# Last row tile in a group of its own, woven with the pair ahead of it, in a two-layer adjacency kernel

## The chip, the cores and the metric

One core of one Trainium2 chip runs the whole kernel. The metric is the device time of one execution in microseconds; the time of the kernel before is the median of three executions. The profile records one further execution instruction by instruction.

## What is computed

The reference takes x (4096 x 256), a 0/1 adjacency matrix adj (4096 x 4096), two 256 x 256 weights and a bias. Each of two layers is a residual step with a layer norm:

```
x = layernorm(x + (A @ (x @ W0 + b)) / deg)            # A = adj != 0, deg = column sums of A
XW = mobius_matvec(W1, x)                              # rows scaled by tanh(|mx|/|x| * artanh|x|) / |mx|
gamma = max(2 / (1 - |XW|^2), 1e-15)
two_mean = (adj @ (gamma * XW)) / clamp(adj @ (gamma - 1))
a_mean = two_mean / (1 + sqrt(max(1 - |two_mean|^2, eps)))
m = mobius_scalar_mul(rowsum(adj), a_mean)             # tanh(r * artanh|a|) * a/|a|
x = layernorm(x + expmap0(relu(logmap0(m))))
```

What matters here is the second layer. For each row of the output it needs the row of adj @ (gamma * XW), 256 numbers with some columns of sums beside them, then the length of that row and the length of its positive (or negative) part, a square root, a logarithm (artanh), a tanh, one factor per row, the residual and the layer norm over 256 columns.

## The kernel before

The 4096 rows are 32 row tiles of 128, named t or T - 1 for the last one; four tiles make a block, and there are eight blocks. `adj` is streamed from memory in chunks of 1 MB, 64 for layer one and 64 for layer two. The SP engine issues these loads into three buffers (`raw`); ScalarE (ACT) converts a chunk into one of three ring buffers (`convert`, L303); TensorE (PE) multiplies it. In layer two each product is made of a low and a high part of the features (`low`, `high`) that are summed in PSUM. For the last two blocks the chunks lie by tile, two chunks to one row tile, so the tiles come ready one after another (`chunk1_by_tile`). The very last tile (`last_tile`, L511 and L514) does its 32 low products first, signals `low_done`, and then 32 high products into another bank.

The rest of layer two is done on vectors of one number per row, in groups of row tiles given by `SECOND`: eight, eight, four, four, two, two, two, two tiles. For a group:

- ACT copies each tile's PSUM result to `sums` (`store_sums`, L359), in the place in its program that a loop over m gives: after the conversion of chunk m, and for tile t at m two above the tile's last chunk. The vector work's ACT parts (`rectify`, L364, a Relu of the tile times a sign, then `function` with Ln, then `function` with Tanh, L286; each followed by `warm`, L281, which loads the table of the other function) stand at m four above the last chunk of the group's last tile.
- VectorE (DVE) squares the positive part and the negative part of each tile with a sum over the columns (`positive_square` L805, `negative_square` L810), makes the signs and the inverse of the denominator (`squares`, or `signs_of_last` L966 to L982 for the last group), the squared length and the two arguments of square roots, asks POOL for the roots (`power`, L232, with semaphores pow_arg and pow_done), and then evaluates a series (`series`, L819 to L826) for small arguments. `mapping` (L881 to L912) makes the argument of Ln from the roots, asks ACT, makes the argument of Tanh, asks ACT, and ends with `factor`.
- `mapped` or, for the last group, `last_pair`: residual of each tile (`residual1`, L916), `bn_stats` and `bn_aggr` for the norm's moments, the variance, a power on POOL (`rstd`); then `last_norm` (L955) normalises each tile on DVE and counts `rows_out`.

`link(ins)` makes DVE's next instruction wait for ins; `begin(ins)` only marks ins, and a later `wait_ge(step, ...)` waits for it. `ask_power` and `ask_function` are separate semaphore increments that follow a link. SP stores the output by blocks of four tiles when rows_out allows (L197), and the last block in three pieces (L201): tiles 28 and 29, tile 30, tile 31.

The last group is (30, 32). Ahead of the last products it does the squares of tile 30 and `signs_of_last`; after them `squares_of_last` adds the high part to `sums` (L992), squares tile 31 and goes on.

Of the kernel before, what the change touches and what calls it, by code (L numbers as in the profile page):

```python
# [7 lines left out]
F = 256  # L8
T = N // P
C = 4  # L10
# [36 lines left out]
SECOND = [(0, 8), (8, 16), (16, 20), (20, 24), (24, 26), (26, 28), (28, 30), (30, 32)]  # L47


def adj_resnorm(nc, x, x_cols, adj_cols, adj_tail, w0, bias, w1, out):  # L50
# [3 lines left out]
    with ExitStack() as ctx:  # L54
# [80 lines left out]
        signs_ready = sem("signs_ready")  # L135
        rectified = sem("rectified")
# [7 lines left out]

        def parts_of(g):
            first, end = SECOND[g]
            if g < len(SECOND) - 1:
                return [slice(first, end)]
            return [slice(first, end - 1), slice(end - 1, end)]
# [8 lines left out]
        def _(sp):  # L158
# [40 lines left out]
            for part in parts_of(len(SECOND) - 2) + parts_of(len(SECOND) - 1):  # L199
                sp.wait_ge(rows_out, part.stop)  # L200
                sp.dma_start(out_rows[Q - 1, :, (part.start % C) * F:((part.stop - 1) % C + 1) * F],  # L201
                             nodes[:, part, :].rearrange("p c f -> p (c f)")).then_inc(out_stored, 16)
            sp.wait_ge(out_stored, 16 * (Q - 1 + 3))

        @block.gpsimd
        def _(pool):
# [59 lines left out]
            for g in range(len(SECOND)):  # L266
                at = slice(*SECOND[g])
                power(triple_roots[:, 0:2, at], triple[:, 0:2, at], halves[:, 0:2, at])
                power(triple_roots[:, 2, at], triple[:, 2, at], halves[:, 2, at])
                for part in parts_of(g):  # L270
                    power(one["rstd"][:, part], one["variance"][:, part], exponents[:, 0, part])

        @block.scalar
        def _(act):
# [131 lines left out]
            for m in range(Q, CHUNKS + 4):  # L406
                if m < CHUNKS:
                    convert(CHUNKS + m)
                for g, (first, end) in enumerate(SECOND):
                    at = slice(first, end)  # L410
                    if m == end_of_tile(end - 1) + 4:
                        rectify(g)
                        function(at, ACT.Ln, ACT.Tanh)
                        if end - first < 8:
                            function(at, ACT.Tanh, ACT.Ln if g < len(SECOND) - 1 else None)
                    if m == end_of_tile(end - 1) + 6 and end - first == 8:
                        function(at, ACT.Tanh, ACT.Ln)
                for t in range(T):
                    if m == min(end_of_tile(t) + 2, CHUNKS):
                        store_sums(t)  # L420

# [149 lines left out]
        def _(dve):  # L571
# [258 lines left out]
            def squares(g):  # L830
# [7 lines left out]
                for t in range(first, end - 1):  # L838
                    positive_square(t)
                    last = negative_square(t)  # L840
                    if t % 2 == 1:
                        link(last)
# [77 lines left out]
            def last_pair():  # L920
                t, u = T - 2, T - 1
                first = begin(residual1(t))
                second = begin(residual1(u))
                dve.wait_ge(step, first)
                link(dve.bn_stats(stats[:, t, :], nodes[:, t, :]))
                first = begin(dve.bn_aggr(moments[:, t, :], stats[:, t, :]))
                dve.wait_ge(step, second)
                second = begin(dve.bn_stats(stats[:, u, :], nodes[:, u, :]))
                dve.wait_ge(step, first)
                first = begin(dve.tensor_scalar(one["variance"][:, t:t + 1], moments[:, t, 1:2], LN_EPS, None, ALU.add))  # L930
                dve.wait_ge(step, second)
                second = begin(dve.bn_aggr(moments[:, u, :], stats[:, u, :]))
                dve.wait_ge(step, first)
                asked = [ask_power()]
                dve.wait_ge(step, second)
                link(dve.tensor_scalar(one["variance"][:, u:u + 1], moments[:, u, 1:2], LN_EPS, None, ALU.add))
                asked.append(ask_power())
                return asked

            def mapped(g):  # L940
                asked = []
                for part in parts_of(g):
                    for t in range(part.start, part.stop):
                        last = residual1(t)
                    link(last)
                    moments_of(range(part.start, part.stop))
                    link(dve.tensor_scalar(one["variance"][:, part], moments[:, part, 1], LN_EPS, None, ALU.add))
                    asked.append(ask_power())
                return asked

            def last_norm(g, asked):
                for part, power in zip(parts_of(g), asked):
                    dve.wait_ge(pow_done, power)
                    for t in range(part.start, part.stop):
                        dve.tensor_scalar(nodes[:, t, :], nodes[:, t, :], moments[:, t, 0:1], one["rstd"][:, t:t + 1],  # L955
                                          ALU.subtract, ALU.mult).then_inc(rows_out, 1)

            def signs_of_last():
                at = slice(T - 2, T)

                def c(n):
                    return one[n][:, at]

                alpha = sums[:, at, F + 1]
                dve.wait_ge(sums_stored, T)
                link(dve.tensor_tensor(c("den"), sums[:, at, F], sums[:, at, F + 2], ALU.add))  # L966
                positive = begin(dve.tensor_scalar(c("positive"), c("den"), 0.0, None, ALU.is_ge))
                size = begin(dve.scalar_tensor_tensor(out=c("den_size"), in0=c("den"), scalar=-1.0, in1=c("den"),
                                                      op0=ALU.mult, op1=ALU.max))
                dve.scalar_tensor_tensor(out=c("alpha_size"), in0=alpha, scalar=-1.0, in1=alpha,  # L970
                                         op0=ALU.mult, op1=ALU.max)
                dve.wait_ge(step, positive)
                sign = begin(dve.scalar_tensor_tensor(out=c("sign"), in0=alpha, scalar=0.0, in1=c("positive"),
                                                      op0=ALU.is_ge, op1=ALU.is_equal))
                dve.wait_ge(step, size)
                link(dve.tensor_scalar(c("den_size"), c("den_size"), EPS, None, ALU.max))
                size = begin(dve.reciprocal(c("inv_size"), c("den_size")))
                dve.wait_ge(step, sign)
                link(dve.tensor_scalar(below[:, at], c("sign"), 0.0, None, ALU.is_gt))
                dve.tensor_scalar(c("sign"), c("sign"), 0.5, None, ALU.subtract)  # L980
                dve.wait_ge(step, size)
                link(dve.scalar_tensor_tensor(out=c("inv_square"), in0=c("inv_size"), scalar=-1.0, in1=c("inv_size"),  # L982
                                              op0=ALU.mult, op1=ALU.mult))

            def squares_of_last():
                at = slice(T - 2, T)

                def c(n):
                    return one[n][:, at]

                dve.wait_ge(chunk_done, 2 * CHUNKS)
                link(dve.tensor_tensor(sums[:, T - 1, 0:F], hi_of_last, sums[:, T - 1, 0:F], ALU.add))  # L992
                positive_square(T - 1)
                link(negative_square(T - 1))
                link(dve.tensor_tensor(c("nom_ss"), c("pos_ss"), c("neg_ss"), ALU.add))
                link(dve.tensor_tensor(c("v2"), c("nom_ss"), c("inv_square"), ALU.mult))
                dve.tensor_scalar(triple[:, 1, at], c("v2"), -1.0, 4.0 * EPS * EPS, ALU.mult, ALU.max)\
                    .then_inc(signs_ready, 1)
                link(dve.tensor_scalar(triple[:, 0, at], c("v2"), 1.0, EPS, ALU.add, ALU.max))
                return series(at)  # L1000

            for g in range(len(SECOND) - 1):
                mapping(g, *squares(g))
                last_norm(g, mapped(g))
            positive_square(T - 2)
            negative_square(T - 2)
            signs_of_last()
            mapping(len(SECOND) - 1, *squares_of_last())
            last_norm(len(SECOND) - 1, last_pair())


# [30 lines left out]
```

## Times and profile before

| | |
|---|---|
| median of 3 executions | 558.37 us (558.02 to 558.45) |
| the profiled execution's own time | 558.3 us |
| its span | 556.5 us |
| PE busy | 541.9 us (97%) |
| DVE busy | 358.3 us (64%) |
| ACT busy | 358.0 us (64%) |
| POOL busy | 121.2 us (22%) |
| DMA, mean over the span | 266 GB/s |

Busy time is the time in which an engine ran instructions, also given as a share of the span. The span is the time from the first to the last record of the profile; the device time is 1.8 us longer. PE is busy from near the start to 543.93 us, and the 12.6 us after that hold only vector work, two tables' functions, roots and stores.

### The profile page before, as it was taken

What the parts mean: (1) busy time and instruction counts of PE and PEld (TensorE: products, weight loads), DVE (VectorE), ACT (ScalarE), POOL (GpSimd) and SP (SyncE); (2) the same over time, 40 slices, a digit from 0 to 9 for tenths busy, and PEclk for the clock granted to TensorE, in tenths of its full rate; (3) what the DMA queues carried; (4) which work ended last, traced back from release to release, by engine and by line L of the source; (5) the groups of instructions that cost most, each with busy time, mean ns of one, the idle gap of its engine ahead of it and who ended that gap; (6) DMA issues with size and microseconds to landing.
All of it is one profiled execution on the core that took longest, in us unless ns stands there. A gap on an engine that the chain in (4) does not pass through costs nothing.

```text
span 556.5 us, 9456 instructions
## 1 busy us (share of the span) xinstructions
PE 541.9 (97%) x3406; PEld 492.8 (89%) x3406; DVE 358.3 (64%) x1442; ACT 358.0 (64%) x417; POOL 121.2 (22%) x136
## 2 busy tenths in 40 slices
PE   8999999999999999999999999999999999999990
PEld 7888888888888888888889999999999999999990
DVE  2898789776977776699778850056205564376676
ACT  3655656565656555577777684586557767597761
POOL 4740202020202010123397530031003020021111
PEclk9999999999999999999999999999999999999996
DMA  7979889989999987400015577769787787868780
GB/s 300 402 266 383 319 331 392 324 318 357 372 385 404 378 317 287 180 2 0 1 57 183 216 281 279 278 226 332 274 296 265 252 300 263 293 236 297 256 324 19
DMA packets 22863, 148.07 MB, mean 266 GB/s; under 512 B 2464, under 2 KB 3104, under 8 KB 6432
## 3 DMA queue, kind: packets, MB, share of 16 engines
q1 hardware_dynamic: 22528, 147.07, 71.3%
q8 instruction: 27, 0.44, 0.3%
q10 hardware_dynamic: 288, 0.39, 0.3%
q14 instruction: 20, 0.16, 0.1%
HBM read 143.26 MB, written 4.19 MB: 265 GB/s over the span
## 4 chain that ended last, share of the span: by engine, by line
PE 95%; DVE 2%; DMA 1%; POOL 1%; issue 0%; ACT 0%; POOLq 0%; SPq 0%; ACTq 0%; DVEq 0%
PE banks L451 42%; PE banks L476 16%; PE banks L478 15%; PE banks L534 5%; PE banks L497 5%; PE banks L498 5%; PE banks L433 5%; PE banks L524 1%; DMA wide<-in_x_cols_dram 1%; PE banks L514 1%; PE banks L511 1%; POOL feats L246 1%; ACT L281 0%; POOL mx_norm L232 0%; DVE nodes L916 0%
## 5 line engine op out<-in xcount | busy, mean ns | idle before, releaser
L451 PE MATMUL banks<-feats,ring 128*128 128x512 f32 x1024 | 241.4, 393 | 0.0
L451 PEld LDWEIGHTS banks<-feats,ring 128*128 128x128 f32 x1024 | 191.2, 188 | 38.7
L611 DVE TENSOR_SCALAR_CACHE_REDUCE marks<-raw 128x512 uint8<-128x512 f32 x256 | 160.4, 682 | 42.9 <-DMA raw<-in_adj_cols_dram 30.0
L476 PE MATMUL banks<-feats,ring 128*128 128x260 f32 x768 | 182.7, 284 | 0.3 <-DVE feats L745 0.3
L478 PE MATMUL banks<-feats,ring 128*128 128x256 f32 x768 | 182.0, 279 | 0.0
L303 ACT ACTIVATE ring<-marks 128x2048 fp32r<-128x2048 uint8 x64 | 122.6, 1916 | 79.5 <-PE banks L451 77.8
L303 ACT ACTIVATE ring<-raw 128x2048 fp32r<-128x2048 f32 x64 | 121.4, 1909 | 59.0 <-PE banks L478 52.4
L478 PEld LDWEIGHTS banks<-feats,ring 128*128 128x128 f32 x768 | 145.8, 190 | 0.1
L476 PEld LDWEIGHTS banks<-feats,ring 128*128 128x128 f32 x768 | 144.2, 188 | 0.8 <-issue 0.8
L805 DVE SCALAR_TENSOR_TENSOR x1T_sb<-wide 128x256 f32<-128x256 f32 x32 | 13.5, 422 | 76.4 <-ACT wide L359 76.0
L497 PE MATMUL banks<-feats,ring 128*128 128x260 f32 x224 | 53.1, 283 | 0.0
L498 PE MATMUL banks<-feats,ring 128*128 128x256 f32 x224 | 53.1, 279 | 0.0
L232 POOL TENSOR_TENSOR triple_roots<-triple,halves 128x4 f32<-128x4 f32 (+3 forms) x16 | 21.0, 1328 | 132.0 <-DVEq L590 132.0
L223 POOL TENSOR_TENSOR nodes<-x1T_sb 128x256 f32<-128x256 f32 x12 | 8.9, 740 | 156.5 <-ACT x1T_sb L318 156.1
L498 PEld LDWEIGHTS banks<-feats,ring 128*128 128x128 f32 x224 | 42.5, 190 | 0.0
L497 PEld LDWEIGHTS banks<-feats,ring 128*128 128x128 f32 x224 | 42.1, 188 | 0.0
L246 POOL TENSOR_SCALAR feats<-wide,scale 128x256 fp32r<-128x256 f32 x32 | 30.8, 980 | 6.2 <-DVEq L732 6.2
L433 PE MATMUL banks<-w_sb,wide 128*128 128x256 f32 x128 | 28.3, 382 | 0.6 <-DMA wide<-in_x_cols_dram 0.4
L433 PEld LDWEIGHTS banks<-w_sb,wide 128*128 128x128 f32 x128 | 24.3, 192 | 4.4 <-DMA wide<-in_x_cols_dram 0.8
L281 ACT ACT_TABLE_LOAD x21 | 26.9, 1283 | 2.0 <-PEq L1021 1.6
L218 POOL TENSOR_TENSOR feats<-nodes,feats 128x256 fp32r<-128x256 f32 x32 | 22.5, 730 | 11.4 <-ACT feats L292 10.8
L232 POOL TENSOR_TENSOR roots<-spread,exponents 128x8 f32<-128x8 f32 x8 | 13.1, 1643 | 52.5 <-DVEq L590 52.5
(146 smaller groups left out, 454.0 us busy)
## 6 DMA issues: line engine op xcount, KB each, us to landing
raw<-in_adj_cols_dram SPq DMA_DIRECT2D x112, 1024.0 KB, 5.8
raw<-in_adj_tail_dram SPq DMA_DIRECT2D x16, 1024.0 KB, 6.2
wide<-in_x_dram SPq DMA_DIRECT2D x4, 1024.0 KB, 8.0
wide<-in_x_cols_dram SPq DMA_DIRECT2D x7, 512.0 KB, 12.3
out_dram<-nodes SPq DMA_DIRECT2D x7, 512.0 KB, 9.1
wide<-in_x_cols_dram SPq DMA_DIRECT2D x2, 256.0 KB, 4.9
w_sb<-in_w_dram ACTq DMA_DIRECT2D x1, 256.0 KB, 3.9
w_sb<-in_w_dram SPq DMA_DIRECT2D x1, 256.0 KB, 8.6
```

The costliest lines, as they stand in the source:

```text
L232: pool.tensor_tensor(dst, src, exponent, ALU.pow).then_inc(pow_done, 1)
L246: pool.tensor_scalar(high[:, t, :], mx[:, t, :], one["scale"][:, t:t + 1], None, ALU.mult)\
L281: act.activation(one["warm"][:, 1:2], one["warm"][:, 0:1], which).then_inc(warmed, 1)
L303: act.activation(ring[:, n % RING, :, :], src, ACT.Copy).then_inc(ring_ready, 1)
L433: last = pe.matmul(banks[:, t % BANKS, 0:F], xT[:, q, c, k, :], w0_sb[:, k, :], start=(k == 0), stop=(k == KT - 1))
L451: last = pe.matmul(acc[:, i, :].rearrange("p (s f) -> p s f", s=2), ring[:, n % RING, c, i * P:(i + 1) * P], both[:, :, C * q + c, :], sta ...
L476: pe.matmul(acc[:, i, 0:G], columns, low[:, t, 0:G], start=(t == 0), stop=False)
L478: last = pe.matmul(acc[:, i, 0:F], columns, high[:, t, :], start=False, stop=(t == T - 1))
L497: pe.matmul(acc[:, i, 0:G], columns, low[:, t, 0:G], start=(t == 0), stop=False)
L498: last = pe.matmul(acc[:, i, 0:F], columns, high[:, t, :], start=False, stop=(t == T - 1))
L534: last = pe.matmul(p_dense[:, u % 2, h * F:(h + 1) * F], x1T[u % 2][:, h * F + k * P:h * F + (k + 1) * P], w1_sb[:, k, :], start=(k == 0), ...
L611: last = dve.tensor_scalar(marks[:, n % BYTES, c, :], raw[:, n % RAW, c, :], 0.0, None, ALU.not_equal, ALU.add, accum_out=deg_parts[:, C * ...
```

## The change

- `SECOND` becomes 8, 8, 4, 5, 2, 2, 2, 1 tiles: (20, 25), (25, 27), (27, 29), (29, 31) and (31, 32). The first six groups keep their code; the last two, the pair 29 and 30 and the end 31, are written out as one sequence.
- ACT computes the sum of squares of tiles 29, 30 and 31 (`sum_square`) instead of adding DVE's two parts; DVE still computes the two parts, after it has asked for the roots.
- The requests to POOL and ACT are made by the instruction itself (`asking_power`, `asking_function`) in the written-out part, and the steps of the series stand between the dependent instructions of the logarithm's argument.
- In DVE's order the pair's whole mapping and its residuals stand ahead of the addition of the last high part; the pair's moments stand between steps of the end's mapping; the pair's normalisation is done by ACT, as Identity with a scale and a bias for each row.
- The last block of the output is stored in two pieces: tiles 28 to 30 (after both of ACT's normalisations) and tile 31.

```
-SECOND = [(0, 8), (8, 16), (16, 20), (20, 24), (24, 26), (26, 28), (28, 30), (30, 32)]
+SECOND = [(0, 8), (8, 16), (16, 20), (20, 25), (25, 27), (27, 29), (29, 31), (31, 32)]
+WOVEN = len(SECOND) - 2
 ...
+            for part in (slice(T - C, T - 1), slice(T - 1, T)):
+                if part.stop < T:
+                    sp.wait_ge(rows_out, part.start + 1)
+                    sp.wait_ge(pair_out, 2)
+                else:
+                    sp.wait_ge(rows_out, T - 2)
 ...
+            pair, end = slice(*SECOND[WOVEN]), slice(T - 1, T)
+            two_roots(pair)
+            part_root(pair)
+            two_roots(end)
+            part_root(end)
+            deviation(pair)
+            deviation(end)
 ...
+            def sum_square(t):
+                act.activation(junk[:, :], sums[:, t, 0:F], ACT.Square, accum_out=one["nom_ss"][:, t:t + 1])\
+                    .then_inc(square_summed, 1)
 ...
                 for t in range(T):
-                    if m == min(end_of_tile(t) + 2, CHUNKS):
+                    if m == end_of_tile(t) + 2:
                         store_sums(t)
+                        if t >= SECOND[WOVEN][0]:
+                            act.wait_ge(sums_stored, t + 1)
+                            sum_square(t)
+            act.wait_ge(parts_squared, 1)
+            rectify(WOVEN)
+            store_sums(T - 1)
+            function(pair, ACT.Ln, ACT.Tanh)
+            function(pair, ACT.Tanh, ACT.Ln)
+            act.wait_ge(sum_of_last, 1)
+            sum_square(T - 1)
+            act.wait_ge(parts_squared, 2)
+            rectify(WOVEN + 1)
+            function(end, ACT.Ln, ACT.Tanh)
+            function(end, ACT.Tanh, None)
+            act.wait_ge(shift_ready, 1)
+            for t in range(pair.start, pair.stop):
+                act.activation(nodes[:, t, :], nodes[:, t, :], ACT.Identity, bias=one["gap"][:, t:t + 1],
+                               scale=one["rstd"][:, t:t + 1]).then_inc(pair_out, 1)
 ...
+            def lengths(at, summed):
+                dve.wait_ge(square_summed, summed)
+                link(dve.tensor_tensor(c("v2"), c("nom_ss"), c("inv_square"), ALU.mult))
+                dve.tensor_scalar(triple[:, 1, at], c("v2"), -1.0, 4.0 * EPS * EPS, ALU.mult, ALU.max)
+                return asking_power(dve.tensor_scalar(triple[:, 0, at], c("v2"), 1.0, EPS, ALU.add, ALU.max))
+
+            def part(at):
+                link(dve.copy_predicated(one["neg_ss"][:, at], below[:, at], one["pos_ss"][:, at]))
+                asked = asking_power(dve.tensor_scalar(triple[:, 2, at], one["neg_ss"][:, at], 1e-38, None, ALU.max))
+                dve.tensor_scalar(below[:, at], triple[:, 1, at], SERIES_BELOW * SERIES_BELOW, None, ALU.is_lt)
+                return asked
+
+            def logarithm(at, roots, root_of_part):
+                sum_ = begin(dve.tensor_scalar(c("v3"), square, HALF_SERIES[5], None, ALU.mult))
+                dve.wait_ge(pow_done, roots)
+                gap = begin(dve.scalar_tensor_tensor(out=c("gap"), in0=t_root, scalar=1.0, in1=s_root,
+                                                     op0=ALU.add, op1=ALU.subtract))
+                dve.scalar_tensor_tensor(out=c("both"), in0=t_root, scalar=1.0, in1=s_root, op0=ALU.add, op1=ALU.add)
+                after(sum_)
+                sum_ = term(HALF_SERIES[4])
+                after(gap)
+                gap = begin(dve.tensor_scalar(c("gap"), c("gap"), GAP_MIN, None, ALU.max))
+                pull = begin(dve.reciprocal(c("pull"), s_root))
+                after(sum_)
+                sum_ = term(HALF_SERIES[3])
+                after(gap)
+                gap = begin(dve.reciprocal(c("gap"), c("gap")))
+                after(sum_)
+                sum_ = term(HALF_SERIES[2])
+                after(gap)
+                asked = asking_function(dve.scalar_tensor_tensor(out=c("arg"), in0=c("both"), scalar=SUM_MAX,
+                                                                 in1=c("gap"), op0=ALU.min, op1=ALU.mult))
 ...
+            positive_square(first)
+            negative_square(first)
+            dve.wait_ge(sums_stored, pair.stop)
+            after(signs(pair))
+            two_roots = lengths(pair, 2)
+            positive_square(second)
+            negative_square(second).then_inc(parts_squared, 1)
+            dve.wait_ge(parts_squared, 1)
+            root_of_part = part(pair)
+            logged = logarithm(pair, two_roots, root_of_part)
+            mapped_to, pulled = tangent(pair, logged)
+            dve.wait_ge(sums_stored, T)
+            inverse = signs(end)
+            after(factors(pair, mapped_to, pulled))
+            residual1(first)
+            moved = begin(residual1(second))
+
+            dve.wait_ge(chunk_done, 2 * CHUNKS)
+            dve.tensor_tensor(sums[:, T - 1, 0:F], hi_of_last, sums[:, T - 1, 0:F], ALU.add).then_inc(sum_of_last, 1)
+            after(moved)
+            stats_made = begin(dve.bn_stats(stats[:, first, :], nodes[:, first, :]))
+            after(inverse)
+            two_roots = lengths(end, 3)
+            positive_square(T - 1)
+            negative_square(T - 1).then_inc(parts_squared, 1)
+            dve.wait_ge(parts_squared, 2)
+            root_of_part = part(end)
+            logged = logarithm(end, two_roots, root_of_part)
+            mapped_to, pulled = tangent(end, logged)
+            stats_made = begin(dve.bn_stats(stats[:, second, :], nodes[:, second, :]))
+            dve.bn_aggr(moments[:, first, :], stats[:, first, :])
+            after(stats_made)
+            link(dve.bn_aggr(moments[:, second, :], stats[:, second, :]))
+            deviations = variances(pair)
+            after(factors(end, mapped_to, pulled))
+            link(residual1(T - 1))
+            stats_made = begin(dve.bn_stats(stats[:, T - 1, :], nodes[:, T - 1, :]))
+            dve.wait_ge(pow_done, deviations)
+            dve.scalar_tensor_tensor(out=one["gap"][:, pair], in0=moments[:, pair, 0], scalar=-1.0,
+                                     in1=one["rstd"][:, pair], op0=ALU.mult, op1=ALU.mult).then_inc(shift_ready, 1)
+            after(stats_made)
+            link(dve.bn_aggr(moments[:, T - 1, :], stats[:, T - 1, :]))
+            deviations = variances(end)
+            dve.wait_ge(pow_done, deviations)
+            normalise(T - 1)
```

## Rows read from the trace of the kernel before

**Rows 1.** Page, part 4: the chain that ended last, by engine.
```profile
PE 95%; DVE 2%; DMA 1%; POOL 1%; issue 0%; ACT 0%; POOLq 0%; SPq 0%; ACTq 0%; DVEq 0%
```
**Rows 2.** Chain of waits, 535 to 557 us: start us, us, what.
```profile
536.25 3.84 PE banks L511 x32
540.09 3.84 PE banks L514 x32
...
544.02 0.44 DVE wide L992
...
545.49 0.17 DVE v L996
...
546.07 0.21 DVE neg_ss L819
...
548.59 0.20 ACT fun L286
...
550.51 0.17 DVE factor L912
...
550.71 0.88 DVE nodes L916 x2
...
552.64 0.55 POOL rstd L232
553.19 0.53 POOLq L54
...
553.74 0.41 DVE nodes L955
```
**Rows 3.** DVE's timeline: start us, us, engine, line, operation, out<-in, xcount [idle before].
```profile
541.63 0.16 DVE L966 TENSOR_TENSOR den<-wide 128x2 f32<-128x2 f32 x1
...
542.66 0.15 DVE L982 SCALAR_TENSOR_TENSOR inv_square<-inv_size 128x2 f32<-128x2 f32 x1
...
547.67 0.16 DVE L881 SCALAR_TENSOR_TENSOR gap<-triple_roots 128x2 f32<-128x2 f32 x1
547.75 0.15 DVE L883 SCALAR_TENSOR_TENSOR both<-triple_roots 128x2 f32<-128x2 f32 x1
...
548.14 0.17 DVE L891 RECIPROCAL gap<-gap 128x2 f32<-128x2 f32 x1
548.34 0.16 DVE L892 SCALAR_TENSOR_TENSOR arg<-both,gap 128x2 f32<-128x2 f32 x1
```
**Rows 4.** ACT's timeline in layer two.
```profile
488.94 1.69 ACT L364 ACTIVATE wide<-wide,sign 128x256 f32<-128x256 f32 x4
...
523.51 3.71 ACT L303 ACTIVATE ring<-raw 128x2048 fp32r<-128x2048 f32 x2
528.71 0.39 ACT L359 ACTIVATE wide<-banks 128x260 f32<-128x260 f32 x1 [1.49 <-PE banks L498]
...
538.39 0.37 ACT L359 ACTIVATE wide<-banks 128x260 f32<-128x260 f32 x1
540.12 0.39 ACT L359 ACTIVATE wide<-banks 128x260 f32<-128x260 f32 x1 [1.36 <-PE banks L511]
545.89 0.91 ACT L364 ACTIVATE wide<-wide,sign 128x256 f32<-128x256 f32 x2 [5.38 <-DVE triple L997]
```
**Rows 5.** ACT's and DVE's timelines at the end of layer one's squares.
```profile
319.05 0.38 ACT L336 ACTIVATE junk<-banks 128x256 f32<-128x256 f32 x1
319.32 0.20 ACT L336 ACTIVATION_READ_ACCUMULATOR junk<-banks 128x1 f32 x1
...
319.63 0.17 DVE L707 TENSOR_SCALAR mx_square<-mx_ss 128x4 f32<-128x4 f32 x1 [0.31 <-ACT junk L336]
```
**Rows 6.** POOL's groups by shape: busy us, mean ns.
```profile
L232 POOL TENSOR_TENSOR triple_roots<-triple,halves 128x4 f32<-128x4 f32 x6 | 6.0, 1008 | 23.4 <-DVEq L590 23.4
...
L232 POOL TENSOR_TENSOR rstd<-variance,exponents 128x2 f32<-128x2 f32 x3 | 2.1, 697 | 18.1 <-DVEq L590 18.1
```
**Rows 7.** SP's timeline, and DMA in 40 slices of 553 to 556.5 us.
```profile
553.66 0.85 SPq L201 DMA_DIRECT2D out_dram<-nodes  x2
...
GB/s 0 0 0 0 0 0 0 0 0 0 0 0 0 0 0 0 0 199 363 363 339 199 35 187 363 339 374 199 35 0 0 0 0 0 0 0 0 0 0 0
```

More of the change, by code:

```diff
@@ L265, in _, with two_roots, part_root, deviation @@
             high_features(7, 5)
-            for g in range(len(SECOND)):
-                at = slice(*SECOND[g])
[L268 to L271, printed above, removed]
+            def two_roots(at):
+                power(triple_roots[:, 0:2, at], triple[:, 0:2, at], halves[:, 0:2, at])
+            def part_root(at):
+                power(triple_roots[:, 2, at], triple[:, 2, at], halves[:, 2, at])
+            def deviation(at):
+                power(one["rstd"][:, at], one["variance"][:, at], exponents[:, 0, at])
+            for g in range(WOVEN):
+                at = slice(*SECOND[g])
+                two_roots(at)
+                part_root(at)
+                deviation(at)
+            pair, end = slice(*SECOND[WOVEN]), slice(T - 1, T)
[5 more added lines that the diff above has]
+            deviation(end)
         @block.scalar
@@ L404, in _ @@
             convert(CHUNKS + 7)
[L406 to L409, printed above, removed]
+            for m in range(Q, CHUNKS):
+                convert(CHUNKS + m)
+                for g, (first, end) in enumerate(SECOND[:WOVEN]):
                     at = slice(first, end)
@@ L414, in _ @@
                         if end - first < 8:
-                            function(at, ACT.Tanh, ACT.Ln if g < len(SECOND) - 1 else None)
+                            function(at, ACT.Tanh, ACT.Ln)
                     if m == end_of_tile(end - 1) + 6 and end - first == 8:
@@ L840, in squares @@
                     last = negative_square(t)
-                    if t % 2 == 1:
+                    if (t - first) % 2 == 1 and t < end - 2:
                         link(last)
@@ L918, in residual1 @@
                                                 op0=ALU.mult, op1=ALU.add)
[L920 to L938, printed above, removed]
@@ L940, in mapped @@
-            def mapped(g):
[L941 to L956, printed above, removed]
@@ L958, in signs_of_last, with normalise @@
-            def signs_of_last():
-                at = slice(T - 2, T)
+            def mapped(g):
+                at = slice(*SECOND[g])
+                for t in range(at.start, at.stop):
+                    last = residual1(t)
+                link(last)
+                moments_of(range(at.start, at.stop))
+                link(dve.tensor_scalar(one["variance"][:, at], moments[:, at, 1], LN_EPS, None, ALU.add))
+                return ask_power()
+            def normalise(t):
+                dve.tensor_scalar(nodes[:, t, :], nodes[:, t, :], moments[:, t, 0:1], one["rstd"][:, t:t + 1],
+                                  ALU.subtract, ALU.mult).then_inc(rows_out, 1)
@@ L961, in c, with after, asking_power, asking_function @@
+            def after(made):
+                dve.wait_ge(step, made)
+            def asking_power(ins):
+                Asked.pow += 1
+                ins.then_inc(pow_arg, 1)
+                return Asked.pow
+            def asking_function(ins):
+                Asked.act += 1
+                ins.then_inc(act_arg, 1)
+                return Asked.act
+            def signs(at):
                 def c(n):
@@ L973, in signs_of_last @@
+                after(size)
+                size = begin(dve.tensor_scalar(c("den_size"), c("den_size"), EPS, None, ALU.max))
+                after(positive)
                 sign = begin(dve.scalar_tensor_tensor(out=c("sign"), in0=alpha, scalar=0.0, in1=c("positive"),
                                                       op0=ALU.is_ge, op1=ALU.is_equal))
-                dve.wait_ge(step, size)
-                link(dve.tensor_scalar(c("den_size"), c("den_size"), EPS, None, ALU.max))
+                after(size)
@@ L977, in signs_of_last @@
                 size = begin(dve.reciprocal(c("inv_size"), c("den_size")))
-                dve.wait_ge(step, sign)
+                after(sign)
                 link(dve.tensor_scalar(below[:, at], c("sign"), 0.0, None, ALU.is_gt))
[L980 to L983, printed above, removed]
@@ new lines, in factors, with variances @@
+            def factors(at, mapped_to, pulled):
+                dve.wait_ge(act_done, mapped_to)
+                after(pulled)
+                return begin(dve.tensor_tensor(one["factor"][:, at], one["fun"][:, at], one["v2"][:, at], ALU.mult))
+            def variances(at):
+                return asking_power(dve.tensor_scalar(one["variance"][:, at], moments[:, at, 1], LN_EPS, None, ALU.add))
+            for g in range(WOVEN):
+                mapping(g, *squares(g))
+                asked = mapped(g)
+                dve.wait_ge(pow_done, asked)
+                for t in range(*SECOND[g]):
+                    normalise(t)
@@ new lines, in _ @@
+            pair, end = slice(*SECOND[WOVEN]), slice(T - 1, T)
+            first, second = range(pair.start, pair.stop)
+            positive_square(first)
[7 more added lines that the diff above has]
+            root_of_part = part(pair)
```

81 lines of the change are left out of this document (49 added, 32 removed).

## The prediction

> **What bounds the kernel now.** I read the chain of waits first. PE holds 95% of it [rows 1], and no wait stands between PE's matmuls up to the last pass, so the kernel is PE's 543.93 us (540.09 + 3.84) and a tail of 12.6 us to the span's end at 556.5 [rows 2]. Then the chain inside the tail: addition of the last high part at 544.02, length at 545.49, Ln at 548.59, factor at 550.51, two residuals, the second of two roots on POOL (552.64, then 0.53 of waiting behind the first), last normalisation 553.74 to 554.15 [rows 2]. Then the timelines of DVE, ACT and SP for what one step costs. A small DVE instruction that waits for the one before starts 0.20 us after it (548.14, 548.34); one that doesn't wait starts 0.08 after (547.67, 547.75) [rows 3]. The output's last data moves until about 555.45, 1.05 us before the end [rows 7].
>
> **Groups 20 to 28.** PE's time must be left alone for any of this to count. A fifth tile costs ACT one Relu more, 0.42 (1.69 / 4) [rows 4], and DVE a residual, moments and normalisation, some 1.4 in all; each of these is spread over chunks of 3.8 us of PE and hidden. The tight place is later. Before, a pair whose last tile is stored at 528.71 occupies ACT until the next store at 538.39, 9.68 us [rows 4]. Tile 28's chunk ends four chunks before 536.25, at 521.1; its store is at 521.1 to 521.4, so the pair (27, 29) holds ACT until about 530.8. Behind it stand the store of tile 29 (0.38), its new square (0.47 + 0.1) [rows 5] and two conversions of 3.71 together [rows 4]: 535.4 to 535.6. PE wants the second at 536.25 [rows 2]. Margin 0.7: cost nothing, and every further microsecond would be PE's.
>
> **The pair, up to PE's end.** Tile 30 is ready at 536.25 and ACT is now free to store it then, instead of at 538.39 [rows 2, 4]: stored 536.67, DVE starts its signs at 536.78 (0.11 from ACT to DVE, [rows 5]). Signs took 1.03 from first to last start [rows 3]; with one link less and the wait at the end 1.12: 537.90. The squares of ACT are there by then (536.71 + 0.47 + 0.11 = 537.29). Length and root arguments, 0.44, ask POOL at 538.34; two roots of two tiles take 1.01 [rows 6] and are there at 539.5. DVE squares tile 30's parts meanwhile (about 0.8, to 539.07), selects and clamps (0.43), and has Ln's argument at 540.34. ACT has two Relus (0.91) and must still store tile 31 (540.12 to 540.51) ahead of Ln [rows 4]: Ln at 540.42, Tanh by 1.63 later, 542.05. DVE then has four links, three more steps, the signs of tile 31 (0.93) and the factor at 542.89, then both residuals (0.88) [rows 2] to 543.96. It could issue the addition at 543.88; PE is done at 543.93. So the addition stays at **544.02**, with 0.1 us to spare. This is the place where the woven order is nearly full.
>
> **The end, from 544.02.**
> - Length. Before: addition to the product v2 1.47 us, with both parts' squares and a sum in between [rows 2]. Now: ACT starts its Square at 544.49, 0.47 for Square and accumulator read, 0.11 to DVE [rows 5]: v2 at 545.07. Gain 0.42. The bound for a source in SBUF instead of PSUM: 0.38 as here up to 0.49 as the Relu [rows 4], so 0.1 less gain at worst. DVE's statistics of tile 29 fill that wait.
> - Ln. Arguments asked at 545.51, one tile's two roots 0.70 [rows 6]: there at 546.3. DVE squares the parts from 545.41 to 546.22, select and clamp to 546.61, first series step, and the gap at 546.68; arg is three links and a displaced issue slot later, 547.32; Ln at 547.54 (0.17 + 0.05). Before, from the select at 546.07 to arg was 2.27 [rows 2, 3], because the series had 4 links of its own; now it is 1.10, a gain of 1.17, of which the squares' move behind the request gives back 0.54 (the select starts at 546.22 although v2 is 0.42 earlier). Ln: 1.05 earlier than 548.59.
> - Factor. Tanh would allow it at 549.46 (Ln to factor 1.92 before, [rows 2]). DVE is later: select at 547.91, 1.13 of mapping, then the inserted statistics of tile 30, two aggregations and the variance, 0.74: factor at 549.78. Gain 0.73, the moments cost 0.32.
> - Tile 31. One residual (0.50), statistics, aggregation, variance, one root of 0.55, normalisation 0.41 [rows 2]: 552.37, against 554.15. Gain 1.78. The pair costs nothing here: it asked for its root at 549.87, has it at 550.66, and its shift stands at 550.83 in the time of the last statistics.
> - The pair on ACT. Starts at 551.04. The Relu with one operand per row takes 0.49, a copy without 0.38 [rows 4]. A second operand may cost nothing (0.91 for the two) or as much as the first, 0.11 each (1.13). I take 1.13: done 552.17.
> - The store. Before, 128 KB twice; 0.88 us from issue to data, 0.40 of data [rows 7]. Tiles 28 and 29 had gone long before. Now 384 KB are issued at 552.20 and 128 KB at 552.53 behind them. 512 KB at the row's 370 GB/s are 1.43 us: data from 553.08 to **554.51**, against 555.45. Tile 31 alone would have been through by 553.8; the queue gives back 0.7 of the gain.
>
> Sum: 0.94 us off. The profiled execution took 558.3 and its median stands at 558.37, 0.07 above, so I predict 557.4.
>
> The Trainium skill, ScalarE: Activation LUTs, "What ACT_TABLE_LOAD costs", states 93 ns for each per-partition pointer operand and 186 ns + 0.833 ns per element: 0.59 for an Identity with two, by which the sum would be the same within 0.04 us. The rows' 0.49 for one pointer agrees.
>
> **Rivals.**
> 1. *The gain is larger: 1.1 to 1.8 us.* If the second operand is free (0.22), instructions on one column are somewhat shorter than on two (some 25 links in the end part at 0.01, 0.2), and the last store's data interleave with the first's. All three together: 556.8. For it: POOL's root falls from 1.01 to 0.70 to 0.55 with fewer columns. Against: the data must all leave, and it is 512 KB.
> 2. *The gain is eaten: 0 to 0.3.* DVE's waits in the woven part cost slots, or ACT starts late and the pair ends last by more. A separate hop costs about 0.1; four such on the path and a dearer Identity leave 558.0.
> 3. *Slower: the addition slips.* Everything of the pair stands ahead of the addition in DVE's queue, and all of the tail behind it. Its margin is 0.1; each microsecond beyond it is lost one to one. From 1.05 us of slip the change loses. What would do it: ACT's Ln for the pair behind a later store, or a root of POOL's late. At a slip of 1.6 us, 558.9. Against it: its pieces are measured ones. The same price is paid if the conversion's 0.7 us margin is missed.
> 4. *Unlinked instructions cost as much as linked ones.* Then weaving the series in brings nothing: select to arg would be 12 steps of 0.20, 2.4 us instead of 1.10, and the same twelve steps would push the addition 1.2 later. Lost 2.5 against 0.94 gained: 559.9. The start times 547.67 and 547.75 speak against it [rows 3]. This would be the rule of the Trainium skill, VectorE: DVE Perf Modes, "Rules for kernel authors", that the pipeline drains after each operation and one should save operations, not semaphores. In this trace small operations overlap, so I give it little.
>
> **How the numbers follow.** Forecast (0.4 to 1.1 off) 0.45; rival 1 0.34; rival 2 0.09; rival 3 0.10; rival 4 0.02. The range: the sum's bounds are 556.8 below and, with rival 2, 558.0 above; I widen to 556.7 and 558.2 to take in a small slip of the addition. A measurement here tells about 0.2%, 1.1 us, from no change, and the sum is just short of that. Faster by over 0.2% (below 557.25): rival 1 and a share of 0.05 of the forecast, 0.39. Slower by over 0.2% (above 559.5): rival 4 and the half of rival 3 in which the slip passes 2.2 us, 0.07. The rest, 0.54.
>
> **What would show it.** In the changed kernel: ACT's store of tile 30 near 536.3; the addition at 544.0 (if later, rival 3); PE's last matmul still at 543.9 (if later, the conversions); small instructions 0.08 apart in the woven part (if 0.20, rival 4); Ln of tile 31 near 547.5 and its factor near 549.8, released by DVE itself and not by Tanh; the last normalisation ending near 552.4; two Identities near 551 to 552.2; one unbroken stretch of output data of 1.4 us. The forecast is wrong if the tail after 543.93 is not between 11.4 and 12.2 us.

## The result, and the profile after

| | before | changed |
|---|---|---|
| median of 17 executions each | 558.18 us | 557.24 us |
| ratio, 95% interval | | 0.9982 (0.9975 to 0.9989) |
| the profiled execution's own time | 558.3 | 557.4 |
| its span | 556.5 | 555.6 |

The change is worth 0.94 us by the medians, 0.17%, and the interval excludes no change. The prediction was 557.4 (556.7 to 558.2).

The chain of waits of the changed kernel, from its tail (start us, us, what), to be laid beside [rows 2]:

```profile
544.21 0.35 DVE wide L1122
544.60 0.30 issue
544.90 0.20 ACT junk L381
545.19 0.17 DVE v L1018
...
549.25 0.34 DVE stats L1133
...
549.84 0.18 DVE variance L1093
550.02 0.07 issue
550.09 0.70 POOL rstd L236
...
552.13 0.41 DVE nodes L971
```

No ACT row stands between 545.19 and the last factor, where [rows 2] has Ln at 548.59: DVE itself is now what the last factor waits for, through tile 30's statistics and the variance. DVE's timeline shows the woven stretch and the end:

```profile
542.89 0.16 DVE L1090 TENSOR_TENSOR factor<-fun,v 128x2 f32<-128x2 f32 x1
543.33 0.88 DVE L957 SCALAR_TENSOR_TENSOR nodes<-wide,factor,nodes 128x256 f32<-128x256 f32 x2 [0.27 <-DVE factor L1090]
544.12 0.42 DVE L1122 TENSOR_TENSOR wide<-banks,wide 128x256 f32<-128x256 f32 x1
...
546.76 0.15 DVE L1041 SCALAR_TENSOR_TENSOR gap<-triple_roots 128x1 f32<-128x1 f32 x1
546.83 0.15 DVE L1043 SCALAR_TENSOR_TENSOR both<-triple_roots 128x1 f32<-128x1 f32 x1
546.90 0.15 DVE L1036 SCALAR_TENSOR_TENSOR v<-v,triple 128x1 f32<-128x1 f32 x1
546.97 0.14 DVE L1047 TENSOR_SCALAR gap<-gap 128x1 f32<-128x1 f32 x1
...
547.35 0.16 DVE L1056 SCALAR_TENSOR_TENSOR arg<-both,gap 128x1 f32<-128x1 f32 x1
...
549.92 0.16 DVE L1090 TENSOR_TENSOR factor<-fun,v 128x1 f32<-128x1 f32 x1
...
552.13 0.41 DVE L971 TENSOR_SCALAR nodes<-nodes,moments,rstd 128x256 f32<-128x256 f32 x1 [0.67 <-POOL rstd L236]
```

The series' steps (L1036) start 0.07 us behind their neighbours and each link still comes within 0.2 us; gap to arg is 0.59. In [rows 2, 3] the same length of work, from the select at 546.07 on, had four links of the series ahead of the gap.

ACT's timeline, with the last conversions, tile 30's store and the pair's normalisation:

```profile
530.86 0.37 ACT L378 ACTIVATE wide<-banks 128x260 f32<-128x260 f32 x1
...
531.67 3.70 ACT L322 ACTIVATE ring<-raw 128x2048 fp32r<-128x2048 f32 x2
536.32 0.39 ACT L378 ACTIVATE wide<-banks 128x260 f32<-128x260 f32 x1 [0.94 <-PE banks L539]
...
540.44 0.20 ACT L305 ACTIVATE fun<-arg 128x2 f32<-128x2 f32 x1
...
547.54 0.20 ACT L305 ACTIVATE fun<-arg 128x1 f32<-128x1 f32 x1 [0.72 <-DVE arg L1056]
...
551.15 1.09 ACT L460 ACTIVATE nodes<-nodes,gap,rstd 128x256 f32<-128x256 f32 x2 [1.80 <-DVE gap L1142]
```

SP issues the two stores from 552.34 on:

```profile
552.34 0.81 SPq L205 DMA_DIRECT2D out_dram<-nodes  x2
```

And what the DMA engines moved in 553 to 556.5 us, in 40 slices, where [rows 7] has two separate humps:

```profile
GB/s 0 70 386 351 492 316 386 492 351 386 421 456 316 235 316 339 339 281 59 0 0 0 0 0 0 0 0 0 0 0 0 0 0 0 0 0 0 0 0 0
```

One unbroken stretch from 553.16 to about 554.6: 512 KB, the last tile's 128 KB behind the 384 of tiles 28 to 30.

### The profile page after: what moved, and what is told of

It is laid out like the page before. It is cut to its first block, busy times and chain, and to the rows that moved or that the text cites. A ratio compares the mean times of both kernels' runs of the same rounds, so it can differ in the third digit from the quotient of the medians.

```text
span 555.6 us, 9447 instructions
## 1 busy us (share of the span) xinstructions
PE 542.0 (98%) x3406; PEld 492.8 (89%) x3406; DVE 356.1 (64%) x1438; ACT 360.7 (65%) x425; POOL 121.1 (22%) x135
## 4 chain that ended last, share of the span: by engine, by line
PE 84%; DVE 9%; POOL 3%; issue 1%; DMA 1%; ACT 0%; POOLq 0%; SPq 0%; DVEq 0%
PE banks L492 36%; PE banks L517 17%; PE banks L519 16%; PE banks L538 5%; PE banks L474 5%; PE banks L539 5%; POOL feats L250 2%; DVE nodes L679 2%; DVE nodes L703 2%; DVE stats L672 1%; DMA wide<-in_x_cols_dram 1%; POOL mx_norm L236 1%; PE banks L575 1%; DVE moments L675 0%; POOL roots L236 0%
## 5 line engine op out<-in xcount | busy, mean ns | idle before, releaser
L236 POOL TENSOR_TENSOR triple_roots<-triple,halves 128x4 f32<-128x4 f32 (+6 forms) x16 | 21.3, 1346 | 137.4 <-DVEq L631 125.9
## 6 DMA issues: line engine op xcount, KB each, us to landing
wide<-in_x_cols_dram SPq DMA_DIRECT2D x7, 512.0 KB, 12.5
out_dram<-nodes SPq DMA_DIRECT2D x7, 512.0 KB, 10.4
```

Source lines behind the costliest of these rows:

```text
L236: pool.tensor_tensor(dst, src, exponent, ALU.pow).then_inc(pow_done, 1)
```

## The experiments

PE's end differs between profiled executions (the addition of the last high part stood at 543.45 to 544.12 where nothing ahead of it was made longer), so I read each trace from the start of that addition on. "Tail" is the span's end less the addition's start. The medians are of 5 to 17 executions; the ratio is to the kernel before on the same chip.

| run | median us | ratio (95%) | addition | tail |
|---|---|---|---|---|
| before | 558.18 | | 544.02 | 12.5 |
| changed | 557.24 | 0.9982 (0.9975 to 0.9989) | 544.12 | 11.5 |
| e1 series apart | 558.83 | 1.0010 (1.0001 to 1.0020) | 545.00 | 12.3 |
| e2 squares on DVE | 557.30 | 0.9987 (0.9977 to 0.9996) | 543.57 | 11.5 |
| e3 statistics early | 556.71 | 0.9972 (0.9962 to 0.9983) | 543.45 | 10.95 |
| e4 tile 28 stored early | 556.77 | 0.9976 (0.9966 to 0.9986) | 543.85 | 11.15 |
| e5 e3 and shift early | 556.07 | 0.9962 (0.9949 to 0.9974) | 543.74 | 10.4 |
| e6 e5 and tile 28 early | 556.16 | 0.9961 (0.9949 to 0.9974) | 543.61 | 10.4 |
| e7 pair on DVE | 556.97 | 0.9980 (0.9971 to 0.9989) | 543.84 | 11.25 |
| e8 five links more | 558.27 | 1.0002 (0.9993 to 1.0012) | 545.09 | 11.5 |
| e9 ACT late | 559.03 | 1.0016 (1.0007 to 1.0025) | 545.62 | 11.5 |
| e10 before, woven | 557.49 | 0.9987 (0.9978 to 0.9996) | 543.80 | 11.9 |
| e11 eight more ahead | 557.19 | 0.9981 (0.9972 to 0.9990) | 543.59 | 11.5 |

**e1: the weave alone undone.**

```
-                sum_ = begin(dve.tensor_scalar(c("v3"), square, HALF_SERIES[5], None, ALU.mult))
+                link(dve.tensor_scalar(c("v3"), square, HALF_SERIES[5], None, ALU.mult))
+                for s in HALF_SERIES[-2:0:-1]:
+                    after(term(s))
                 dve.wait_ge(pow_done, roots)
 ...             # gap, both, pull, max, reciprocal, arg as in the kernel before
```

> The changed kernel with the series' steps linked one behind the other ahead of the roots' use, as in the kernel before. Theory 1 (steps that are not linked start 0.08 us apart and fill the gaps of linked ones): the pair's Ln comes 0.8 us later, so DVE issues the addition of the last high part near 544.9 instead of 544.1, and the last tile's argument of Ln is another 0.9 later; together 1.7 us, 558.9 to 559.0. Theory 2 (each instruction costs its 0.20 wherever it stands, and the gain came from the split and from ACT): within 0.2 us of the changed kernel's 557.24.

Measured: 1.6 us slower than the changed kernel, and slower than the kernel before. DVE's timeline of e1:

```profile
545.00 0.42 DVE L1114 TENSOR_TENSOR wide<-banks,wide 128x256 f32<-128x256 f32 x1
...
547.75 0.74 DVE L1036 SCALAR_TENSOR_TENSOR v<-v,triple 128x1 f32<-128x1 f32 x4
548.53 0.16 DVE L1043 SCALAR_TENSOR_TENSOR gap<-triple_roots 128x1 f32<-128x1 f32 x1
...
549.11 0.16 DVE L1053 SCALAR_TENSOR_TENSOR arg<-both,gap 128x1 f32<-128x1 f32 x1
```

The addition slips by 0.9, because the pair's mapping ahead of it has grown, and arg (the argument of Ln) comes 4.11 after the addition instead of 3.23. Both pieces are those of theory 1, each within 0.1. Theory 2 falls. The Trainium skill, VectorE: DVE Perf Modes, "Rules for kernel authors", advises to minimise the number of operations and not the semaphores. For small operations the measurement decides otherwise: both kernels have the same operations, and their order alone is worth 1.6 us.

**e10: the weave alone, in the kernel before.**

```
+                if at.start == T - 2:
+                    return roots_asked, part_asked      # series left to mapping
 ...
+                    dve.wait_ge(step, sum_)
+                    sum_ = term(HALF_SERIES[4])
+                    dve.wait_ge(step, gap)
+                    gap = begin(dve.tensor_scalar(c("gap"), c("gap"), GAP_MIN, None, ALU.max))
 ...             # and so on, in the changed kernel's order
```

> The kernel before, with one thing of the change alone: in the last group (tiles 30 and 31) the series' steps stand between the dependent steps of the logarithm's argument. Theory 1 (the series' four links vanish, but the roots of two tiles, there at 547.1, are then waited for, where DVE came at 547.67): Ln 0.5 to 0.6 earlier, 0.5 off the kernel before. Theory 2 (the series' whole 0.8 to 1.1 us is gained as in the changed kernel): 0.8 or more off. Theory 3: nothing.

Measured: 0.7 us off by the medians (interval 0.2 to 1.2), 0.6 by the tail. DVE's timeline of e10:

```profile
546.48 0.16 DVE L889 TENSOR_SCALAR v<-triple 128x2 f32<-128x2 f32 x1
546.88 0.16 DVE L891 SCALAR_TENSOR_TENSOR gap<-triple_roots 128x2 f32<-128x2 f32 x1 [0.24 <-POOL triple_roots L232]
...
547.50 0.16 DVE L906 SCALAR_TENSOR_TENSOR arg<-both,gap 128x2 f32<-128x2 f32 x1
```

The new wait is the one that theory 1 named: DVE now stands 0.24 us for the roots of two tiles (1.01 us on POOL), so 0.6 of the series' 0.8 is gained. One local edit to the kernel before brings most of what the whole change brings; 557.49 and 557.24 are not told apart by their intervals, the tails (11.9 and 11.5) are 0.4 apart.

**e2: ACT's sum of squares.** The changed kernel, with the last tile's squares summed on DVE:

```
-            act.wait_ge(sum_of_last, 1)
-            sum_square(T - 1)
 ...
-            after(moved)
-            stats_made = begin(dve.bn_stats(stats[:, first, :], nodes[:, first, :]))
-            after(inverse)
-            two_roots = lengths(end, 3)
+            dve.wait_ge(sum_of_last, 1)
             positive_square(T - 1)
             negative_square(T - 1).then_inc(parts_squared, 1)
             dve.wait_ge(parts_squared, 2)
+            link(dve.tensor_tensor(one["nom_ss"][:, end], one["pos_ss"][:, end], one["neg_ss"][:, end], ALU.add))
+            after(inverse)
+            two_roots = lengths(end, 2)
+            after(moved)
+            stats_made = begin(dve.bn_stats(stats[:, first, :], nodes[:, first, :]))
```

> The last tile's sum of squares is added on DVE again, both parts squared ahead of the request for roots; tile 29's statistics stand in POOL's time instead. Theory 1 (the two orders are balanced: what stands behind the request must be waited for anyway): length 0.4 us later, Ln only 0.2 later, 557.4. Theory 2 (ACT's sum is worth its whole 0.42): 557.7.

Measured: 557.30; arg stands 3.29 us after the addition instead of 3.23. ACT's sum is worth 0.06 us at this place. The request for the roots is 0.4 sooner with it, but two things take that back. The changed kernel has its roots at 546.49, and DVE, busy with the squares, the select and the clamp, uses them only at 546.76, 0.27 later; in e2 DVE waits for them. And POOL itself is slower in the changed kernel, 0.81 us for the same request that takes 0.70 in e2:

```profile
545.68 0.81 POOL L236 TENSOR_TENSOR triple_roots<-triple,halves 128x2 f32<-128x2 f32 x1 [5.51 <-DVE triple L1020]
```

```profile
545.52 0.70 POOL L236 TENSOR_TENSOR triple_roots<-triple,halves 128x2 f32<-128x2 f32 x1 [5.90 <-DVE triple L1018]
```

(The first row is of the changed kernel, the second of e2.) Theory 1 holds, and the loss is smaller than it said.

**e7: who normalises the pair.**

```
-            dve.scalar_tensor_tensor(out=one["gap"][:, pair], ...).then_inc(shift_ready, 1)
+            normalise(first)
+            normalise(second)
 ...             # ACT's two Identities left out; SP waits for DVE's count of rows
```

> The changed kernel with the pair normalised by DVE, in the place where it makes the shift, instead of by ACT. Theory 1 (the queue of stores decides when the last data leave, not the last tile): tile 31's normalisation 0.6 later, the pair's store 0.5 earlier, the last data 0.15 sooner, 557.1. Theory 2 (DVE's time is the bound and ACT's two Identities take it off): 0.6 slower, 557.8.

Measured: 556.97, tail 0.2 shorter. The first store is issued at 551.43, 7.59 after the addition; in the changed kernel at 552.34, 8.22 after. The last tile's normalisation starts 8.51 after the addition instead of 8.01, and the time still falls. So the last tile's chain did not decide the end of the changed kernel; the queue of stores did. In e7 the queue is gone, as the DMA engines show (550 to 556 us in 40 slices), and the last tile's store now runs by itself:

```profile
GB/s 0 0 0 0 0 0 0 0 0 0 0 0 0 0 0 410 389 389 369 389 492 185 0 0 212 362 273 27 0 0 0 0 0 0 0 0 0 0 0 0
```

To hand the pair to ACT brought nothing, and by the tail it cost 0.2 us; the intervals of the medians don't separate the two.

**e4: less to store at the end.**

```
+            for part in (slice(T - C, T - 3), slice(T - 3, T - 1), slice(T - 1, T)):
+                if part.stop == T - 3:
+                    sp.wait_ge(rows_out, T - 3)
```

> Tile 28 is stored by itself as soon as it is normalised (near 533.5 us), so that the last piece but one is 256 KB instead of 384. Theory 1 (the last stores are one unbroken stretch of data that begins when the pair is done): 128 KB less, 0.35 us off, 556.9. Theory 2 (the last store's own time from its issue decides): no change, 557.2.

Measured: 556.77, tail 0.33 shorter. The chains of DVE and ACT are as in the changed kernel; 128 KB less stand ahead of the last store. Theory 1 holds; it had 0.35.

**e3 and e5: the moments off the way, then the shift too.**

```
-            stats_made = begin(dve.bn_stats(stats[:, first, :], nodes[:, first, :]))
+            dve.bn_stats(stats[:, first, :], nodes[:, first, :])
+            stats_made = begin(dve.bn_stats(stats[:, second, :], nodes[:, second, :]))
 ...
+            mapped_to, pulled = tangent(end, logged, [         # one between each pair of links
+                lambda: dve.bn_aggr(moments[:, first, :], stats[:, first, :]),
+                lambda: made.append(begin(dve.bn_aggr(moments[:, second, :], stats[:, second, :]))),
+                lambda: (after(made[0]), made.append(variances(pair)))])
 ...             # e5 also: the pair's shift (gap) ahead of factors(end), not behind the last bn_stats
```

> Tile 30's statistics stand behind tile 29's, in DVE's wait for ACT's square, and the aggregations and the variance in the gaps between the first links behind Ln. Theory 1 (the inserted moments hold the last factor back): the factor comes when Tanh is ready, near 549.5 instead of 549.9, and all behind it with it: 0.45 off, 556.8. Theory 2 (the store's queue or the fixed part decides): no change, 557.2. If the gaps are not really free, the argument of Tanh slips and the gain is 0.1 to 0.2.

> The early statistics of the run before, and the pair's shift ahead of the last tile's factor in DVE's order, so that ACT normalises the pair right behind its Tanh. Theory 1 (with the pair's 384 KB gone 1.2 us sooner the last tile's 128 KB wait for nothing): the first store is issued 1.2 us earlier, the last data end about 0.8 us sooner than with early statistics alone, 555.9. Theory 2 (the last tile's own chain, or the time from the last data to the end, decides): no more than early statistics alone, 556.7.

Measured: 556.71 and 556.07. In e3 the last factor stands 5.26 us after the addition instead of 5.80. In e5 SP's first issue and the DMA engines (550 to 556 us in 40 slices) show the rest:

```profile
550.52 1.69 SPq L205 DMA_DIRECT2D out_dram<-nodes  x2
```

```profile
GB/s 0 0 0 0 0 0 0 0 0 410 389 389 410 451 389 185 0 0 273 355 232 14 0 0 0 0 0 0 0 0 0 0 0 0 0 0 0 0 0 0
```

Two humps with a gap: the pair's 384 KB are gone before the last tile's 128 KB start. The first store is issued 6.78 after the addition where e3 has 7.68: 0.9 sooner, not the 1.2 of theory 1. The shift waited 0.28 us for POOL ahead of the factor, so the factor gave back 0.2 of e3's 0.54 and the gain of e5 over e3 is 0.6 and not 0.8. With 0.9962 (0.9949 to 0.9974) it beats both kernels, 1.2 us under the changed one by the medians, 1.1 by the tail.

**e6: the two store cures together.** e5 with e4's edit.

> The same, with tile 28 stored by itself near 533 us. Theory 1 (the queue ahead of the last store is already gone): no further gain, 555.9. Theory 2 (bytes at the end still count): another 0.35 off.

Measured: 556.16, the same as e5. Once no data stand ahead of the last store, fewer bytes bring nothing.

**e8: a longer queue ahead of the addition.**

```
+            for _ in range(5):
+                link(dve.tensor_scalar(one["deg"][:, 0:1], one["deg"][:, 0:1], 1.0, None, ALU.mult))
             dve.wait_ge(chunk_done, 2 * CHUNKS)
```

> The changed kernel with five more linked instructions on one column (nothing reads what they write) ahead of the addition of the last high part in DVE's order. Theory 1 (DVE's order is full up to the addition, and a slip there is paid one to one): addition 1.0 later, 558.2. Theory 2 (slack of DVE or of the store's queue takes it up): within 0.3 of 557.24.

Measured: 558.27, addition at 545.09, tail unchanged at 11.5: 1.0 us paid one to one. The woven order has no slack there.

**e9: the conversions' margin.**

```
+                        if t == SECOND[WOVEN][0]:
+                            for k in range(5):
+                                act.wait_ge(extra, k) if k else act.wait_ge(square_summed, 1)
+                                act.activation(junk[:, :], sums[:, t, 0:F], ACT.Square).then_inc(extra, 1)
```

> The changed kernel with five more Squares on ACT (nothing reads what they write), one behind the other, after tile 29's sum of squares, so that the last two conversions come 2.3 us later. Theory 1 (the conversion's margin before PE wants it is 0.9 us and beyond it PE stands): the last tile's products start 1.4 us later and everything with them, 558.6 to 558.7. Theory 2 (the ring's other buffers take it up): no change, 557.2.

Measured: 559.03, 1.8 us over the changed kernel by the medians, 1.5 by the traces (addition at 545.62). The last tile's low products in the changed kernel, and in e9 together with the conversions ahead of them:

```profile
536.12 4.00 PE L552 MATMUL banks<-feats,ring 128*128 128x260 f32 x32
```

```profile
533.82 3.71 ACT L323 ACTIVATE ring<-raw 128x2048 fp32r<-128x2048 f32 x2
537.59 4.10 PE L558 MATMUL banks<-feats,ring 128*128 128x260 f32 x32 [1.53 <-ACT ring L323]
```

In the changed kernel PE waits for no conversion at its last tiles; the second one ended at 535.37, 0.75 before PE's last tile began. In e9 PE starts 0.06 after the conversion's end, so the margin is 0.7, as the prediction had it, and not theory 1's 0.9. ACT was 2.15 later (533.82 instead of 531.67) and PE 1.47 later to start and 0.1 slower over its first 32 products. The mechanism is theory 1's; its price of 1.4 was 0.1 too small by the traces. The 0.3 us between the traces and the medians are within the interval (0.5 us to either side).

**e11: the pause.**

```
+            for i in range(8):
+                dve.tensor_scalar(one["deg"][:, i:i + 1], one["inv_deg"][:, i:i + 1], 1.0, None, ALU.mult)
             dve.wait_ge(sums_stored, pair.stop)
```

> The changed kernel with eight small instructions more on DVE (nothing reads what they write) in its wait for tile 30, where they cost nothing. It asks about the 0.24 us that DVE stood between the pair's factor and its first residual. Theory 1 (the pause belongs to a position in DVE's stream of instructions): it is found about eight instructions earlier, and factor to residual is 0.20; the time stays at 557.2. Theory 2 (it belongs to these two instructions or to their waits): it stays where it is.

Measured: 557.19. Factor to residual is 0.19 here:

```profile
542.49 0.16 DVE L1090 TENSOR_TENSOR factor<-fun,v 128x2 f32<-128x2 f32 x1
542.68 0.88 DVE L957 SCALAR_TENSOR_TENSOR nodes<-wide,factor,nodes 128x256 f32<-128x256 f32 x2
543.59 0.42 DVE L1124 TENSOR_TENSOR wide<-banks,wide 128x256 f32<-128x256 f32 x1
```

So the pause does not belong to these two instructions or their waits: theory 2 falls. But it is not found eight instructions earlier either, nor elsewhere between 536.34 and 542.49, so theory 1 is not shown; it may lie under a wait. What the pause costs is small: the addition starts 0.04 after the end of PE's last record here, 0.17 in the changed kernel and 0.11 in the kernel before, where DVE has nothing else to do.

## Why the prediction was right, point by point

- *Groups 20 to 28 cost nothing.* Right. The second conversion ended at 535.37 where 535.4 to 535.6 was written; e9 shows that the margin of 0.7 is real and is all there is.
- *Tile 30's store near 536.3, Ln of the pair at 540.42, its factor at 542.89.* 536.32, 540.44, 542.89.
- *The addition stays at 544.02 with 0.1 to spare.* Missed by 0.1. The working was sound up to the factor; then DVE stood 0.24 us longer before the first residual than in any link of [rows 3], which I had not foreseen, and PE itself ended 0.04 later. The step was the tightest of the sum, and e8 shows that its price is one to one.
- *Length 0.42 sooner.* As a time it is right: 1.07 after the addition where 1.05 was written. As a gain it misleads: e2 shows that the edit is worth 0.06, because what was moved behind the request then has to be waited for. My sum held this as "gives back 0.54" (its own times give 0.57) and credited the rest to the series; it never put the two orders beside each other.
- *Ln at 547.54.* 547.54, and 3.42 after the addition, where 3.52 was written: steps on one column start 0.07 apart instead of 0.08, and this made good most of the late addition. POOL's two roots of one tile took 0.81 and not 0.70; they end at 546.49, 0.27 before DVE comes to use them, so the mis-sized term cost nothing.
- *Factor at 549.78, held by the pair's moments.* 549.92, held by them: e3 takes them away and gains 0.54. The term was 0.32, too small: Tanh allows the factor 5.26 after the addition where I had 5.44, and DVE comes at 5.80 where I had 5.76.
- *Last normalisation ends at 552.37.* 552.54: 1.61 sooner than [rows 2], of 1.78.
- *The pair on ACT 1.13.* 1.09, 0.58 for the second of the two. From the figures of the Trainium skill, ScalarE: Activation LUTs, "What ACT_TABLE_LOAD costs", the estimate for two per-partition operands and 256 elements is 0.59; the trace agrees.
- *The stores' queue gives back 0.7.* Data until about 554.6 where 554.51 was written. This was the term that made the forecast: without it, by the last tile's chain alone, it would have been 1.6. e4 (0.33 for 128 KB), e7 (the last tile 0.5 later, the time shorter) and e5 with e6 (the queue gone, then fewer bytes worth nothing) show it three ways.
- *Sum 0.94.* 0.94 by the medians, 0.9 by the profiled executions. The agreement to the hundredth is luck: the addition came 0.1 late, Ln's chain was 0.1 shorter, the last normalisation ended 0.17 late and the data about 0.1 late, and the executions of the changed kernel alone lie 0.8 apart.
- *Rivals.* Of rival 2 only the pause came, and within the 0.1 of the addition; the Identities were not dearer than written. Rival 3, the slip of the addition, was near: e1 and e8 are it, at 0.9 and 1.0 us. Rival 4 fell with e1. Rival 1 needed a free second operand, which isn't one, and a last tile that isn't held by the store.

What the prediction did not work out is how much of the gain needs the rest of the change. The weave alone brings 0.6 to 0.7 to the kernel before (e10), and without it the rest of the change is a loss of 0.6 (e1).

## What to carry to other kernels

In a chain of small dependent VectorE operations, other steps placed between the links are nearly free. But where such a chain ends in a wait for another engine's result, it can be shortened only down to the time of that result (e10, e2): compare the two orders whole, not edit by edit. Follow the end to the last byte: work that is taken off the last tile is worth nothing while a bigger store stands in front of its own. Whatever is put ahead of the instruction that waits for the bound engine must end before that engine does, and its margin is to be written down, for beyond it every tenth is paid.

## What was not expected of the hardware

- A pause of 0.24 us on DVE between two instructions of which the second waits for the first. It is in the changed kernel and in e2 to e9 at the same place (0.41 to 0.44 from factor to residual instead of 0.20), in e1 one instruction earlier, and gone in e11. A packet of the instruction queue follows it by 0.5 to 0.8 us in the changed kernel, e1, e2, e5 and e8. Whether it is the fetching of instructions stays open.
- POOL's power takes longer where DVE squares a tile (`positive_square`, `negative_square`) at the same time: the last tile's two roots 0.81 us against 0.70 in e2, where those squares are done before, and the pair's four 1.11 against the 1.01 of [rows 6]. No run changes that alone, so the cause is not shown.
- A select of one number per row runs as another form, COPY_PREDICATED_SCALAR, and takes 0.20 to 0.22 us, where the form for two takes 0.16 to 0.21.
- The same PE work ended up to 0.7 us apart in the profiled executions of kernels that differ only behind it; tails have to be compared from PE's end on.
